# Expert answers, layer norm and features in one block, next weights on two queues; self-attention softmax in two halves of eight heads

## The edit

The eight loads of answers get a buffer each (the fourth pair lies over the experts' weights) and are issued in a row. Behind every two pieces VectorE takes the layer norm's statistics of four sequences; ScalarE takes the root and normalizes, TensorE turns X back and ScalarE copies it to XT, all in the experts' block. The layer norm's block, the block that clears semaphores and the blocks of the weights and of the turn are gone. The weights of the next self attention are issued inside its own block, half on SyncE's queue and half on ScalarE's, and every engine waits there for all six; the semaphores are cleared behind them, and the loads for the cross attention come after that. In both self attentions the subtraction, the exponential and the sum are each made in two instructions of eight heads. A late buffer (Y) moves into another tile's memory.

```diff
-def narrow_attention(c, name, X, XT, K, w, scale, rope=None, bias=None, loads=None, side=None):
+def narrow_attention(c, name, X, XT, K, w, scale, rope=None, bias=None, own=None, loads=None, side=None):
...
+                    for dst, src in own[0::2]:
+                        sp.dma_start(dst, src).then_inc(own_in, 16)
+                    c.clear_retired(sp)
                     for dst, src in loads[0]:
                         sp.dma_start(dst, src).then_inc(loads[1], 16)
...
+                if own is not None:
+                    pe.wait_ge(own_in, 16 * len(own))
...
-                        pe.wait_ge(shifted, n)
+                        pe.wait_ge(shifted, 2 * n)
...
+                if own is not None:
+                    for dst, src in own[1::2]:
+                        act.dma_start(dst, src).then_inc(own_in, 16)
+                    act.wait_ge(own_in, 16 * len(own))
...
                 def exponentials(n):
-                    act.wait_ge(shifted, n + 1)
-                    act.activation(Pm[:, n % 3, :, :], Pm[:, n % 3, :, :], ACT.Exp, scale=scale).then_inc(exp_done, 1)
+                    for half in range(2):
+                        act.wait_ge(shifted, 2 * n + half + 1)
+                        part = Pm[:, n % 3, HH * half:HH * (half + 1), :]
+                        act.activation(part, part, ACT.Exp, scale=scale).then_inc(exp_done, 1)
...
-                    dve.tensor_tensor(Pm[:, n % 3, :, :].rearrange("q (j i) k -> q j i k", j=4), Sv,
-                                      mx[:, :, :].rearrange("q (j i) o -> q j i o", j=4).to_broadcast([T, 4, 4, T]),
-                                      ALU.subtract).then_inc(shifted, 1)
+                    for half in range(2):
+                        heads, banks = slice(HH * half, HH * (half + 1)), slice(2 * half, 2 * half + 2)
+                        dve.tensor_tensor(Pm[:, n % 3, heads, :].rearrange("q (j i) k -> q j i k", j=2), Sv[:, banks],
+                                          mx[:, heads, :].rearrange("q (j i) o -> q j i o", j=2)
+                                          .to_broadcast([T, 2, 4, T]), ALU.subtract).then_inc(shifted, 1)
 
                 def add_up(n):
-                    dve.wait_ge(exp_done, n + 1)
                     if n >= 2:
                         dve.wait_ge(scaled, 2 * (n - 1))
-                    link(dve.tensor_reduce(sm[:, n % 2, :, :].rearrange("q h o -> q (h o)"), Pm[:, n % 3, :, :],
-                                           AX_X, ALU.add))
+                    for half in range(2):
+                        heads = slice(HH * half, HH * (half + 1))
+                        dve.wait_ge(exp_done, 2 * n + half + 1)
+                        last = dve.tensor_reduce(sm[:, n % 2, heads, :].rearrange("q h o -> q (h o)"),
+                                                 Pm[:, n % 3, heads, :], AX_X, ALU.add)
+                    link(last)
                     dve.reciprocal(sm[:, n % 2, :, :], sm[:, n % 2, :, :]).then_inc(sums, 1)
...
-    layernorm(c, "ff0l", X)
...
         flat = [t.rearrange("t b d -> t (b d)") for t in (XR[:, 0, :, :], XR[:, 1, :, :], A[:, :, :])]
+        flat.append(w["wgu"][0:T, 0, :, :].rearrange("t e n -> t (e n)"))
         SIZE = PB * TOPK * D
         answers = [t[:, i * SIZE:(i + 1) * SIZE] for t in flat for i in range(2)]
...
+        def load_answers(eng):
+
+            for i in range(TILES - OUTR, TILES):
+                done_out(eng, i)
+            for n in range(PIECES):
+                rows = n * PB * T * TOPK
+                eng.dma_start(answers[n].rearrange("t (b n) -> t b n", b=PB),
+                              a["m_out"][rows:rows + PB * T * TOPK, :].rearrange(
+                                  "(b t k) d -> t b (k d)", b=PB, k=TOPK)).then_inc(r_in[n], 16)
...
-                for i in range(TILES - OUTR, TILES):
-                    done_out(sp, i)
-                for n in range(PIECES):
-                    if n >= NA:
-                        sp.wait_ge(r_added, n - NA + 1)
-                    rows = n * PB * T * TOPK
-                    sp.dma_start(answers[n % NA].rearrange("t (b n) -> t b n", b=PB),
-                                 a["m_out"][rows:rows + PB * T * TOPK, :].rearrange(
-                                     "(b t k) d -> t b (k d)", b=PB, k=TOPK)).then_inc(r_in[n % NA], 16)
+                load_answers(sp)
...
+                def turn_back(g):
+                    pe.wait_ge(x_done, GB * (g + 1))
+                    pe.wait_ge(th_sb, TILES)
+                    if g >= 2:
+                        pe.wait_ge(xt_new, DC * (g - 1))
+                    for ch in range(DC):
+                        for j in range(GB):
+                            last = pe.transpose(HB[:, g % 2, ch, j * T:(j + 1) * T],
+                                                X[:, g * GB + j, ch * P:(ch + 1) * P], K["ident"][0:T, 0:T])
+                        last.then_inc(x_back, 1)
+
+                for g in range(G):
+                    turn_back(g)
...
+                def root(g):
+                    act.wait_ge(var_done, g + 1)
+                    act.activation(sc[:, seqs(g), :], sc[:, seqs(g), :], ACT.Sqrt).then_inc(sd_done, 1)
+
+                def normalize(g):
+                    act.wait_ge(ready, g + 1)
+                    for b in range(g * GB, (g + 1) * GB):
+                        act.activation(X[:, b, :], X[:, b, :], ACT.Identity, scale=sc[:, b, :],
+                                       bias=nb[:, b, :]).then_inc(x_done, 1)
+
+                def take_back(g):
+                    for ch in range(DC):
+                        act.wait_ge(x_back, g * DC + ch + 1)
+                        act.activation(XT[:, ch, g * GT:(g + 1) * GT], HB[:, g % 2, ch, 0:GT],
+                                       ACT.Copy).then_inc(xt_new, 1)
+
+                for g in range(G):
+                    root(g)
+                    if g >= 1:
+                        take_back(g - 1)
+                    normalize(g)
+                take_back(G - 1)
...
+
+                def factors(g):
+                    dve.wait_ge(sd_done, g + 1)
+                    link(dve.reciprocal(sc[:, seqs(g), :], sc[:, seqs(g), :]))
+                    dve.scalar_tensor_tensor(out=nb[:, seqs(g), :], in0=mv[:, seqs(g), 0:1], scalar=-1.0,
+                                             in1=sc[:, seqs(g), :], op0=ALU.mult, op1=ALU.mult).then_inc(ready, 1)
+
                 for n in range(PIECES):
-                    dve.wait_ge(r_in[n % NA], 16 * (n // NA + 1))
-                    r = answers[n % NA].rearrange("t (b k d) -> t b k d", b=PB, k=TOPK)
+                    dve.wait_ge(r_in[n], 16)
+                    r = answers[n].rearrange("t (b k d) -> t b k d", b=PB, k=TOPK)
                     link(dve.tensor_tensor(r[:, :, 0, :], r[:, :, 0, :], r[:, :, 1, :], ALU.add))
                     xg = X[:, n * PB:(n + 1) * PB, :]
                     link(dve.tensor_tensor(xg, xg, r[:, :, 0, :], ALU.add))
                     dve.wait_ge(pair_done, n + 1)
-                    dve.tensor_tensor(xg, xg, r[:, :, 2, :], ALU.add).then_inc(r_added, 1)
+                    link(dve.tensor_tensor(xg, xg, r[:, :, 2, :], ALU.add))
+                    for b in range(n * PB, (n + 1) * PB):
+                        last = dve.bn_stats(st[:, b, :], X[:, b, :])
+                    link(last)
+                    g = n // 2
+                    if n % 2:
+                        for b in range(g * GB, (g + 1) * GB):
+                            last = dve.bn_aggr(mv[:, b, :], st[:, b, :])
+                        link(last)
+                        dve.tensor_scalar(sc[:, seqs(g), :], mv[:, seqs(g), 1:2], 1e-5, None,
+                                          ALU.add).then_inc(var_done, 1)
+                    elif n:
+                        factors(g - 1)
+                factors(G - 1)
...
-        R, Y = c.sb(s, "R", [T, B, D]), c.sb(s, "Y", [T, B, D])
+        R = c.sb(s, "R", [T, B, D])
+        Y = v["cx"][0:T].rearrange("t i c k -> t (i c k)")[:, 0:B * D].rearrange("t (b d) -> t b d", b=B)
...
-            c.stage = "ff0"
             with ExitStack() as s:
-                A = c.sb(s, "A", [T, B, D])
-                latent_and_experts(c, X, A, K, a)
-            c.clear_sems()
-        if 4 in stages:
-            with ExitStack() as s:
+                c.stage = "la"
+                XT = c.sb(s, "XT", [P, DC, N])
+                with ExitStack() as s2:
+                    c.stage = "ff0"
+                    A = c.sb(s2, "A", [T, B, D])
+                    latent_and_experts(c, X, A, XT, K, a)
+                c.retire()
                 v = early_tiles(c, s)
                 loads, landed = early_loads(v, a), nc.alloc_semaphore(name="early_landed")
                 with ExitStack() as s2:
                     c.stage = "sa1"
-                    XT = c.sb(s2, "XT", [P, DC, N])
```

(41 more changed lines are left out.)

## The program it belongs to

```python
x = _layernorm(x + _L0_attn_ref(x, ...))      # 16 heads of 16, causal softmax over 100 keys
x = _layernorm(x + _L0_xattn_ref(x, ctx_2048, ctx_2048))
x = _layernorm(x + _L0_ffn_ref(x, ...))       # latent attention, then top 4 of 16 experts and a shared one
x = _layernorm(x + _L1_attn_ref(x, ...))      # 16 heads of 16, rotary, causal softmax
x = _layernorm(x + _L1_xattn_ref(x, ctx_2048, mask_BxS2_ik0, ...))
x = _layernorm(x + _L1_ffn_ref(x, ...))       # top 1 of 8 experts
# in _L0_ffn_ref:
routed = jnp.einsum('te,teh->th', wfull, down)    # the sum over a token's four experts
return hid + (routed + shared).reshape(b, s, h)
# in both self attentions:
attn = jax.nn.softmax(scores, axis=-1)
```

## Baseline

| | |
|---|---|
| time, median of 3 runs | 2939.96 us (2934.52 to 2940.55) |
| the profiled execution | 2945.73 us, its span 2943.9 us |
| PE busy | 2552.4 us (87%) |
| DVE busy | 1502.7 us (51%) |
| ACT busy | 1357.3 us (46%) |
| POOL busy | 733.0 us (25%) |
| granted clock of TensorE, mean | 0.929 |

### Profiler output for the unedited kernel

One profiled execution on the slowest core, in us unless ns is written; L12 is line 12 of the kernel. 1 busy time (PEld: TensorE's weight loads), 2 busy tenths in 40 slices (PEclk: granted clock), 3 DMA queues, 4 the chain that ended last, 5 costly groups with the idle time before them and its releaser, 6 DMA issues. The chain is left out here.

```text
span 2943.9 us, 71563 instructions
## 1 busy us (share of the span) xinstructions
PE 2552.4 (87%) x28853; PEld 1730.2 (59%) x28853; DVE 1502.7 (51%) x3002; ACT 1357.3 (46%) x2123; POOL 733.0 (25%) x848
## 2 busy tenths in 40 slices
PE   7969999999989999998459944978999999998495
PEld 4635666666656666665336732655666666665384
DVE  5767888888862222222514444763444444445402
ACT  5547777777763333332102212544555555555312
POOL 2445544445410100100373332531000000000502
PEclk9979999999999999998679976989999999999697
DMA  2046777777752000000423341001101110100241
GB/s 69 1 112 172 208 199 196 203 204 199 186 178 98 0 0 0 0 1 0 147 76 96 101 126 65 1 12 55 45 23 45 45 44 24 45 24 30 103 149 52
DMA packets 87462, 245.48 MB, mean 83 GB/s; under 512 B 17677, under 2 KB 34023, under 8 KB 82759
## 3 DMA queue, kind: packets, MB, share of 16 engines
q1 hardware_dynamic: 76595, 223.25, 26.1%
q0 software_dynamic: 9264, 17.78, 1.9%
q10 hardware_dynamic: 1406, 1.62, 0.2%
HBM read 147.70 MB, written 30.26 MB: 60 GB/s over the span
## 5 line engine op out<-in xcount | busy, mean ns | idle before, releaser
L1575 DVE TENSOR_REDUCE xa_mx<-xa_SB 100x1 f32<-100x482 f32 (+1 forms) x768 | 487.7, 656 | 95.1 <-PE xa_SB L1336 63.3
L2341 ACT ACTIVATE xa_Pb<-xa_ST 128x800 f32<-128x800 f32 x384 | 300.7, 835 | 301.2 <-PE xa_ST L2245 301.2
L1473 ACT ACTIVATE xa_Pb<-xa_ST 128x600 f32<-128x600 f32 x512 | 335.7, 670 | 118.9 <-PE xa_ST L1368 84.2
L1336 PE MATMUL xa_SB<-xa_KS,xa_QS 96*100 96x482 bf16 (+1 forms) x768 | 300.2, 392 | 5.5 <-DMA xa_KS<-xa_kp 3.6
L2424 DVE TENSOR_TENSOR xa_V<-xa_PV,xa1k_bv 128x256 f32<-128x256 f32 x192 | 81.5, 424 | 331.0 <-PE xa_PV L2229 331.0
L1364 PE MATMUL xa_ST<-xa_QS,xa_KS 99*128 99x100 bf16 x3072 | 237.9, 210 | 3.5 <-ACT xa_Pb L1473 2.1
L2434 DVE TENSOR_SCALAR xa_Pb<-xa_Pb,xa_hi 128x800 f32<-128x800 f32 x384 | 226.3, 629 | 12.4 <-ACT xa_Pb L2341 11.4
L2229 PE MATMUL xa_PV<-xa1k_wv,xa1k_cx 128*128 128x256 f32 x768 | 207.4, 392 | 4.2 <-DVE xa_V L2424 4.2
L1385 PE MATMUL xa_OB<-xa_Pb,xa_V 128*17 128x100 f32 x6144 | 207.8, 253 | 0.3 <-ACT xa_Pb L1473 0.3
L1364 PEld LDWEIGHTS xa_ST<-xa_QS,xa_KS 99*128 99x128 bf16 x3072 | 176.0, 99 | 52.1 <-issue 21.1
L2245 PE MATMUL xa_ST<-xa_Qd,xa_kT 32*128 32x200 f32 x3072 | 184.5, 354 | 11.3 <-ACT xa_Pb L2341 9.7
(11 more groups left out here) (402 smaller groups left out, 4615.4 us busy)
## 6 DMA issues: line engine op xcount, KB each, us to landing
xa_KS<-xa_kp SPq DMA_DIRECT2D x384, 192.0 KB, 3.6
xa_V<-in_ctxV SPq DMA_DIRECT2D x64, 408.0 KB, 4.5
xa_kf<-in_ctxT SPq DMA_DIRECT2D x32, 768.0 KB, 5.4
xa1k_cx<-in_ctxT SPq DMA_DIRECT2D x16, 1536.0 KB, 6.7
ff_w<-in_L1f_w SPq DMA_DIRECT2D x16, 1024.0 KB, 7.2
m_in<-in_k_pad_rows SPq DMA_DIRECT2D x1, 8385.0 KB, 32.3
moe_xr<-m_in SPq DMA_DIRECT2D x65, 129.0 KB, 2.1
moew_wgu<-in_L0m_wgu SPq DMA_DIRECT2D x1, 5632.0 KB
```

The lines of the kernel that those rows point to most:

```text
L1336: last = pe.matmul(SB[0:T, k % 2, 0:hi - lo], QS[0:STK, q, j, :], KS[0:STK, q, j, lo:hi], start=True, stop=(part < 2), skip_group_check=True)
L1473: act.activation(Pb[:, half, j, :].rearrange("k (c t) -> k c t", c=2), ST[0:KB, k % 2, :, 0:3 * T], ACT.Exp, scale=HD ** -0.5).then_inc(S[ ...
L1575: dve.tensor_reduce(mx3[:, q % 2, j, part:part + 1], SB[0:T, k % 2, 0:CUTS[part + 1] - CUTS[part]], AX_X, ALU.max).then_inc(S["maxed"], 1)
L2341: act.activation(Pb[:, n % 2, :, i, :], ST[:, :, 2 * T * i:2 * T * (i + 1)], ACT.Exp, scale=HD ** -0.5).then_inc(exp_done, 1)
```

## Expected

The answers' loads were taken to set the pace up to the last piece; behind it 3, 2, 2.5, 4, 3 and 8 us make 22 to 23 instead of 37.2. About 15 us there and 3 in the attentions gave 2922 us, 2907 to 2935.

## Timing with the edit

Change in run time: -0.7%.

The changed kernel takes 2917.49 us (median of ten runs, 2909.43 to 2926.51), the kernel before 2939.55 us (ten runs, 2924.96 to 2945.90). The ratio is 0.993 with a 95% interval of 0.9912 to 0.9948: faster by about 22 us. Both kernels spread by some 20 us from run to run, so differences of a few us are read from the traces, stretch by stretch.

A forecast was written before the change was run, and what follows sets the result against it.

The forecast's parts named there:

- The sum: Behind the last piece's first sum, up to the next attention: six terms giving 22 to 23 us instead of 37.2.
- a lag of VectorE behind the loads: Between the experts and the next attention, at the last piece: VectorE runs 2 us behind the answers' loads.
- the end of the block: Between the last copy to XT and the weights: one block end stays, 0.5 to 6 us, taken as 3.
- The block ends: Around the layer norm: 5.71 us before statistics and 5.5 us after normalization are block ends; one stays.
- The answers' loads set the pace up to the last piece.: Between experts and next attention: loads, four to five us each on one queue, set the pace and stay.
- The buffers: At the answers' loads: extra buffers bring next to nothing, as loads stay on one queue at four to five us each.
- The attentions: In both self attentions: TensorE's order sets the pace, the softmax is ahead; the halves gain 3 us in all.
- the first sequence's chain: At each self attention's first sequence: the halves shorten only this chain, by about 1.5 us per attention.
- The fixed cost: In the attentions' halves: 0.15 us of VectorE per extra instruction, mostly inside its idle time.
- The slower side: If the halves' cost falls on the path, 13 us, and weights land 8 us later: about 2943 us; slower, chance 0.04.
- the sharing: At the next attention's start: weights share the DMA engines with the cross attention's context and land 8 us later.

## Review

### Why the prediction was right, and which steps missed

The prediction said 2922 us, 2907 to 2935; measured were 2917.49, against 2939.55 before. The main cause is the one it named: the layer norm and the turn of X moved under the loads of the answers. From the landing of the last answers, told by the start of GpSimd's sum of them, to the attention's first matmul the kernel before took 37.2 us and the changed one 17.3. With the same block and the same instructions, but all of the norm behind the last sum, it took 31.9 us. So 14.6 of the 19.9 us come from doing the norm piece by piece, and 5.3 from fewer blocks and the new place of the weights' loads. In that run the last sum came no earlier (42.2 against 41.4 us behind the last expert tile's copy); its execution took 2931.2 us, above all ten of the changed kernel.

- The sum. From the landing of the last piece to the attention's first matmul the prediction had 22 to 23 us instead of 37.2; it is 17.3 (1766.85 to 1784.17), and 17.4 in the run with only the softmax put back. Its terms, predicted and measured: adding the last piece 3 and 2.1; a lag of VectorE behind the loads 2 and 1.2; statistics, root and factors 2.5 and 2.1; normalizing, turning and copying 4 and 4.5; the end of the block 3 and 0.3; the weights 8 and 7.15. The forecast of 15 us gained there was 5 short, 2.7 of them at the block's end. 2922 less these 5 us is about what was measured, so the total did not come near by errors that cancel.
- The block ends. The 5.71 us ahead of the layer norm and the 5.8 us behind it (5.5 in the prediction) were both read as the price of a block. They are two things. The first is GpSimd: with its pair sums given to VectorE in the kernel before, the 5.71 us fell to 0.32. In the changed kernel GpSimd's last sum ends at 1768.11, 8.6 us before the block is done otherwise, so its 7.0 us are hidden. The second holds a clearing of semaphores, which takes 5.1 us of SyncE's queue in the changed kernel and stands there behind the weights' issue; its share of the 5.8 us is inferred from this and wasn't measured alone. Put ahead of the weights in the changed kernel, the clears delay SyncE's loads by 4.8 us and the attention by 2.3.
- "The answers' loads set the pace up to the last piece." This step held, though VectorE is busy 94 to 97% of each window up to the last sum and so looks like the limit. GpSimd's last sum begins as its load lands, and VectorE's first sum of that piece 1.2 us later. Part of the busy time is instructions held beside GpSimd's sums. Before, VectorE's second sum took 1.63 us beside GpSimd's pair sum, and 0.69 with the pair sums on VectorE. After, three of the 24 sums are stretched, and a 100x4 addition of 0.17 us lasts 0.64 and 1.17 us, each time to the end of GpSimd's sum. The Trainium skill, "SBUF — State Buffer", section "Who interferes with whom", states that a VectorE instruction with two SBUF inputs contends with a GpSimd instruction that reads SBUF, and that one with at most one input does not, outside the 2-port performance modes. The trace agrees for the sums, which have two inputs, and for the statistics, which have one and take 0.75 us beside GpSimd's sum or without it. The 100x4 addition has one input; no row shows in which mode it ran.
- The buffers. They were said to bring next to nothing, and that holds as far as shown: from the first to the last piece's sum it took 32.0 and 26.65 us with six buffers in two runs, 28.0 with eight alone in the kernel before, and 28.0 in the changed kernel. The last piece landed 43.6 us behind the last tile's copy in the profile before and 38.0 after; five other runs lie between 38.1 and 40.4, one of them with six buffers. So those 5.6 us of the 25.4 between the two profiles aren't shown to be the change's.
- The attentions. Three us were said, 1.5 for the first sequence's chain in each. In the first attention the maxima of all sequences take 122.0 us against 121.9 before: nothing, though from the first to the second sequence's maxima it is 8.3 against 8.9 (10.0 in one other run with halves). In the second attention that step takes 8.4 us, against 10.0 before and 9.5 with only the softmax put back, and in all two to three us are gained against runs with the whole softmax. The fixed cost, set at 0.15 us per extra instruction, is 0.07 for VectorE (1.89 against 1.82).
- The slower side did not come about: the halves' cost stayed inside VectorE's wait for the projection, and the context's load is issued 5.1 us behind the weights, 0.7 us before the attention's first matmul. With the clears ahead of the weights that load followed them by 0.46 us, and the attention still began 4.4 us after SyncE's first weight load; no run shows the 8 us that this side gave to the sharing.

The 27.0 us between the two profiled spans hold 4.5 us lost at the end of the first attention, where the granted clock was 0.64 from 165 to 184 us after and 0.91 before, so TensorE's last projections took 3.7 us in place of 1.9. The runs with halves reached the next stage's first score matmul between 192.4 and 197.6 us, those with the whole softmax between 193.1 and 196.9, so that loss isn't shown to be the halves'.

### What to carry to other kernels

Work that follows a run of loads is worth cutting to the loads' pieces even when the engine that does it comes out full: at 94% busy it cost nothing here, because the loads set the pace and part of the busy time was waiting beside GpSimd, while the same chain behind the last piece cost 14 us, because its steps wait for one another. When an engine looks full, check when each piece landed before calling that engine the limit. Before pricing the end of a block, find which engine leaves it last and what it did last; an engine's closing instruction can be moved ahead or given away. Housekeeping such as clearing semaphores belongs behind the issue of the loads that the next block waits for.

### What was not expected of the hardware

A GpSimd sum as a block's last work holds the block for 7.0 us from its end (6.99 in two kernels), and for 0.32 us from VectorE's last sum where GpSimd has none. The loads of 800 KB pieces ran at 179 and 226 GB/s in two runs with six buffers and between 207 and 240 in five with eight (1740 to 1750 us). Clearing the semaphores took 5.1 us of SyncE's queue. A VectorE instruction of 0.17 us stayed on record for 1.17 us beside GpSimd's sum.
